# One product for the shared expert, routing weights sent earlier, and new orders of work in a transformer layer's kernel

**Trace summary.** The page is one execution under the profiler, slowest core; times in us unless marked ns, Lnnn a source line. Parts: engine busy times, 40 slices in busy tenths (PEclk is TensorE's granted clock), DMA queues, the critical chain, the costliest instruction groups (busy, mean ns, idle before and its releaser), DMA issues.

```text
span 1035.5 us, 20942 instructions
## 1 busy us (share of the span) xinstructions
PE 998.1 (96%) x5428; PEld 837.6 (81%) x5428; DVE 784.5 (76%) x2025; ACT 642.6 (62%) x1338; POOL 561.1 (54%) x634
## 2 busy tenths in 40 slices
PE   5999999999999999999999999997999999999998
PEld 4788888888888888888888888885777777777786
DVE  5777778677877777777868778775978778787764
ACT  2666666466666556666746666655766566667664
POOL 4655553555555455555445555532866566566565
PEclk9999999999999999999999999999999999999999
DMA  8100000000000000000000000004384483582580
GB/s 256 42 0 0 0 0 1 1 0 0 0 0 0 0 0 0 0 0 0 0 0 2 0 0 0 0 1 101 68 173 87 90 175 70 105 175 61 116 176 10
DMA packets 30534, 44.30 MB, mean 43 GB/s; under 512 B 3200, under 2 KB 13088, under 8 KB 30112
## 3 DMA queue, kind: packets, MB, share of 16 engines
q1 hardware_dynamic: 30496, 43.86, 18.8%
HBM read 41.23 MB, written 2.62 MB: 42 GB/s over the span
## 4 chain that ended last, share of the span: by engine, by line
PE 78%; DVE 6%; DMA 5%; ACT 4%; issue 4%; POOL 2%; SPq 0%; DVEq 0%; POOLq 0%; ACTq 0%
PE mixed L377 24%; PE turned L1332 12%; PE scores L1319 8%; PE scores L377 8%; PE scores L1324 6%; PE project L377 6%; PE scores L1320 6%; PE turned L377 6%; DMA kT_hl<-w_rows 4%; DVE probs L978 1%; DVE probs L991 1%; POOL pT_hl L591 1%; ACT scores L1225 1%; ACT pT_hl L1203 1%; DMA w_rows<-wq 1%
## 5 line engine op out<-in xcount | busy, mean ns | idle before, releaser
L492 POOL TENSOR_SCALAR probs<-probs,rtotal 128x512 f32<-128x512 f32 (+7 forms) x256 | 190.5, 748 | 180.7 <-DVE rtotal L665 179.1
L1089 ACT ACTIVATE pT_hl<-turned 128x512 fp32r<-128x512 f32 (+3 forms) x384 | 186.0, 485 | 157.2 <-PE turned L1332 157.2
L377 PE MATMUL mixed<-pT_hl,v_hl 128*128 128x512 f32 (+3 forms) x1152 | 271.4, 363 | 0.2
L591 POOL TENSOR_TENSOR pT_hl<-probs,pT_hl 128x512 fp32r<-128x512 f32 x136 | 176.3, 1300 | 117.0 <-ACT pT_hl L1203 116.6
L671 DVE TENSOR_TENSOR pT_hl<-turned,pT_hl 128x512 fp32r<-128x512 f32 (+3 forms) x384 | 210.9, 552 | 32.7 <-ACT pT_hl L1089 30.0
L377 PEld LDWEIGHTS mixed<-pT_hl,v_hl 128*128 128x128 f32 x1152 | 185.3, 190 | 22.3 <-DVE pT_hl L671 1.8
L1332 PE MATMUL turned<-eye,probs 128*128 128x128 f32 x1152 | 183.9, 273 | 0.7 <-DVE pT_hl L671 0.7
L1081 ACT ACTIVATE probs<-probs,nmax 128x512 f32<-128x512 f32 (+6 forms) x224 | 160.1, 716 | 29.8 <-DVE nmax L660 29.8
L660 DVE CUSTOM_DVE_ANT_0 probs<-scores,mask_row 128x512 f32<-128x512 f32 (+6 forms) x224 | 152.7, 684 | 32.4 <-PE scores L1324 31.9
L1332 PEld LDWEIGHTS turned<-eye,probs 128*128 128x128 f32 x1152 | 142.1, 141 | 36.4 <-DVE pT_hl L671 6.8
L1319 PE MATMUL scores<-kT_hl,qT_hl 128*128 128x512 f32 (+5 forms) x384 | 145.7, 381 | 5.7 <-issue 3.9
(11 more groups left out here) (147 smaller groups left out, 1355.4 us busy)
## 6 DMA issues: line engine op xcount, KB each, us to landing
kT_hl<-w_rows SPq DMA_DIRECT2D x16, 512.0 KB, 6.0
qT_hl<-w_rows SPq DMA_DIRECT2D x16, 512.0 KB, 10.0
wo_hl<-w_rows SPq DMA_DIRECT2D x16, 512.0 KB, 13.3
arena<-w_rows SPq DMA_DIRECT2D x16, 512.0 KB, 16.4
out_dram<-x SPq DMA_DIRECT2D x8, 256.0 KB, 5.9
x<-in_L_attn_x_dram SPq DMA_DIRECT2D x3, 512.0 KB, 7.2
w<-in_L_ffn_Wg_dram SPq DMA_DIRECT2D x1, 1024.0 KB, 6.8
w<-in_L_ffn_Wu_dram SPq DMA_DIRECT2D x1, 1024.0 KB, 7.4
```

The source lines that it names most:

```text
L377: mm = pe.matmul(to, left[a], right[c], start=first and n == 0, stop=last and n == 2)
L492: pool.tensor_scalar(probs[:, at], probs[:, at], rtotal[:, i:i + 1], 1.0, ALU.mult, ALU.mult)\
L591: pool.tensor_tensor(act_hl[:, LO, z, :], hf[:, r, :], f32(act_hl[:, HI, z, :]), ALU.subtract)\
L1089: act.activation(pT_hl[:, HI, s % RING, at], turned[s % 2][:, at], ACT.Copy).then_inc(p_high, 1)
```

**Timings so far.**

| what | value |
|---|---|
| device time, median of 3 | 1036.4 us (1036.38 to 1036.68) |
| the profiled execution | 1037.3 us, span 1035.5 us |
| TensorE busy | 998.1 us, 96% of the span |
| VectorE busy | 784.5 us, 76% |
| ScalarE busy | 642.6 us, 62% |
| GpSimd busy | 561.1 us, 54% |
| TensorE busy in the first 30 us | 17.09 us |
| TensorE busy from 30 to 700 us (attention) | 663.40 of 670 us |
| TensorE busy from 720 to 960 us (expert tiles) | 231.86 of 240 us |
| TensorE busy from 1000 us to the end | 30.49 of 36 us |

**Reference program.**

```python
h = _layernorm(x) * (1 + ca) + sa
x = x + ga * _L0_attn_ref(h, Wq, bq, Wkv, bkv, Wo)
h = _layernorm(x) * (1 + cb) + sb
# feed-forward part on h
aff = sigmoid(h @ Wr + br)
top_v, top_i = top_k(aff, 8)
w_full[token, top_i] = top_v / (sum(top_v) + 1e-09)
shared = (silu(h @ Wg_s + bg_s) * (h @ Wu_s + bu_s)) @ Wd_s + bd_s
gate = silu(einsum('th,ehi->eti', h, Wg) + bg)
up = einsum('th,ehi->eti', h, Wu) + bu
down = einsum('eti,eih->eth', gate * up, Wd) + bd
routed = einsum('te,eth->th', w_full, down)
x = x + gb * (shared + routed)
```

**Patch.** The shared expert's gate and up weights (64 columns each) now lie side by side in one weight tile, so that one product gives both; its down weights lie in partitions 64 to 127 of theirs, the experts' down biases in partitions 0 to 31. The routing weights, turned once in place of three copies, go into partitions 0 to 31 of the shared expert's hidden rows; the separate bias product and its splitting are gone. The orders of the expert tile are new, with the turn of the next tile's weights some units earlier. The first row takes the split of the key and value weights to ScalarE and GpSimd in an earlier place, and has keys ahead of values. The tails' orders are new too. In the last tile the output is scaled, turned, added and stored in two halves, and VectorE splits the last two hidden rows. The transposes of the probabilities wait for each block alone, in reverse order.

```diff
-PE_FIRST = [("x", 0), ("values", 0), ("keys", 0), ("x", 1), ("project", 0), ("project", 1), ("keys", 1), ("score", 3),
+PE_FIRST = [("x", 0), ("keys", 0), ("x", 1), ("project", 0), ("values", 0), ("keys", 1), ("score", 3), ("project", 1),
             ("score", 2), ("score", 1), ("values", 1), ("score", 0), ("score", 7)]
-DVE_FIRST = [("stats", 0), ("mod", 0), ("x", 0), ("stats", 1), ("mod", 1), ("x_low", 0), ("x", 1), ("k_sum", 0),
-             ("query", 0), ("x_low", 1), ("k_low", 0), ("query", 1), ("max", 3), ("max", 2), ("k_sum", 1),
-             ("inverse", 3), ("v_low", 0), ("max", 1), ("k_low", 1), ("inverse", 2), ("max", 0), ("inverse", 1),
-             ("inverse", 0), ("v_low", 1), ("max", 7)]
-ACT_FIRST = [("x", 0), ("x_high", 0), ("x", 1), ("k_high", 0), ("x_high", 1), ("exp", 3), ("v_high", 0), ("exp", 2),
-             ("k_high", 1), ("v_high", 1), ("wo", 0), ("exp", 1), ("exp", 0)]
-POOL_FIRST = [("rstd", 0), ("rstd", 1), ("weights", 0), ("query", 0), ("query", 1), ("norm", 3), ("weights", 1),
-              ("norm", 2), ("norm", 1), ("norm", 0), ("wo", 0)]
+DVE_FIRST = [("stats", 0), ("mod", 0), ("x", 0), ("stats", 1), ("x_low", 0), ("x", 1), ("k_sum", 0), ("mod", 1),
+             ("query", 0), ("x_low", 1), ("k_low", 0), ("k_sum", 1), ("max", 3), ("query", 1), ("max", 2),
+             ("k_low", 1), ("inverse", 3), ("inverse", 2), ("max", 1), ("v_low", 0), ("max", 0), ("v_low", 1),
+             ("inverse", 1), ("mod", 2), ("inverse", 0), ("max", 7)]
+ACT_FIRST = [("wkv", 0), ("x", 0), ("x_high", 0), ("x", 1), ("x_high", 1), ("k_high", 0), ("v_high", 0),
+             ("k_high", 1), ("exp", 3), ("exp", 2), ("v_high", 1), ("exp", 1), ("exp", 0), ("wo", 0)]
+POOL_FIRST = [("rstd", 0), ("wkv", 0), ("rstd", 1), ("weights", 0), ("query", 0), ("query", 1), ("weights", 1),
+              ("norm", 3), ("norm", 2), ("norm", 1), ("norm", 0), ("wo", 0)]
 
...
-PE_TILE = [("gate", 4), ("up", 4), ("down", 1), ("gate", 5), ("gate", 6), ("down", 2), ("up", 5), ("down", 3),
-           ("up", 6), ("x2", 0), ("gate", 7), ("down", 4), ("up", 7), ("gate", 8), ("down", 5), ("logits", 0),
-           ("up", 8), ("gate", 9), ("up", 9), ("down", 6), ("gate", 10), ("up", 10), ("gate", 11), ("down", 7),
-           ("up", 11), ("gate", 12), ("down", 8), ("down", 9), ("up", 12), ("gate", 13), ("up", 13), ("weights", 0),
-           ("gate", 14), ("up", 14), ("down", 10), ("gate", 15), ("up", 15), ("down", 11), ("gate", 16), ("down", 12),
-           ("up", 16), ("gate", 0), ("up", 0), ("gate", 1), ("down", 13), ("up", 1), ("down", 14), ("gate", 2),
-           ("down", 15), ("down", 16), ("up", 2), ("gate", 3), ("up", 3), ("down", 0), ("out", 0)]
...
+PE_TILE = [("gate", 4), ("up", 4), ("gate", 5), ("up", 5), ("down", 1), ("gate", 6), ("down", 2), ("gate", 7),
+           ("up", 6), ("x2", 0), ("gate", 8), ("down", 3), ("down", 4), ("up", 7), ("logits", 0), ("up", 8),
+           ("down", 5), ("gate", 9), ("gate", 10), ("up", 9), ("down", 6), ("gate", 11), ("down", 7), ("up", 10),
+           ("down", 8), ("gate", 12), ("up", 11), ("gate", 13), ("weights", 0), ("down", 9), ("up", 12), ("up", 13),
+           ("gate", 14), ("gate", 15), ("down", 10), ("up", 14), ("up", 15), ("down", 11), ("gate", 16), ("down", 12),
+           ("gate", 0), ("gate", 1), ("gate", 2), ("up", 0), ("down", 13), ("down", 14), ("down", 15), ("up", 1),
+           ("down", 16), ("gate", 3), ("up", 2), ("out", 0), ("up", 3), ("down", 0)]
...
-        weight3 = probs[:, 6 * HALF:6 * HALF + BLOCKS * 3 * EXPERTS].rearrange("p (k n) -> p k n", k=BLOCKS)
+        weight = probs[:, 6 * HALF:6 * HALF + BLOCKS * EXPERTS].rearrange("p (k e) -> p k e", k=BLOCKS)
         act_hl = pT_hl
         routing = peT[:, :].rearrange("p (j k e) -> p j k e", j=4, k=BLOCKS)
         lg, aff, rest, chosen = [routing[:, j] for j in range(4)]
         x2T = hT[:, :].rearrange("p (r t) -> p r t", r=2)
         x2T_hl = hT_hl[:, :, :].rearrange("p a (r t) -> p a r t", r=2)
-        weightT = v_hl[0:3 * EXPERTS, 0, :].rearrange("p (r t) -> p r t", r=2)
-        w_row = wq[0:EXPERTS, :, :].rearrange("p (r h) d -> p r (h d)", r=2)
+        hf_last = qT[:, :].rearrange("p (r t) -> p r t", r=2)
...
-                sp.dma_start(w3[:, m, PAIRS, 0:INNER], one).then_inc(ffn_in, 16)
-            sp.dma_start(w3[0:INNER, 2, PAIRS, :], Wd_s).then_inc(ffn_in, 16)
+                sp.dma_start(w3[:, 0, PAIRS, INNER * m:INNER * (m + 1)], one).then_inc(ffn_in, 16)
+            sp.dma_start(w3[INNER:, 2, PAIRS, :], Wd_s).then_inc(ffn_in, 16)
+            sp.dma_start(w3[0:EXPERTS, 2, PAIRS, :], bd).then_inc(ffn_in, 16)
             for m, (many, one) in enumerate(((bg, bg_s), (bu, bu_s))):
                 sp.dma_start(b2[:, m, 0:PAIRS], many).then_inc(ffn_in, 16)
-                sp.dma_start(b2[0:INNER, m, PAIRS:UNITS], one).then_inc(ffn_in, 16)
+                sp.dma_start(b2[INNER * m:INNER * (m + 1), m, PAIRS:UNITS], one).then_inc(ffn_in, 16)
             sp.dma_start(bds[:], bd_s).then_inc(ffn_in, 16)
             sp.dma_start(wr[:], Wr).then_inc(ffn_in, 16)
             sp.dma_start(br_rows[:], br.rearrange("(a e) -> a e", a=1).broadcast_to([P, EXPERTS])).then_inc(ffn_in, 16)
-            for c in range(3):
-                sp.dma_start(bd3[c * EXPERTS:(c + 1) * EXPERTS, :], bd).then_inc(ffn_in, 16)
...
-                sp.dma_start(w_dram[t], w_row[:, t % 2, :]).then_inc(w_stored, 16)
+                sp.dma_start(w_dram[t], hf_last[0:EXPERTS, t % 2, :]).then_inc(w_stored, 16)
...
-            store(BATCH * TILES - 1)
-            sp.wait_ge(stored, 16 * BATCH * TILES)
+            last = BATCH * TILES - 1
+            for c in range(2):
+                sp.wait_ge(out_done, last + 1 + c)
+                at = slice(last * 4 + 2 * c, last * 4 + 2 * c + 2)
+                sp.dma_start(od[:, at, :], x[:, at, :]).then_inc(stored, 16)
...
+                    elif what == "wkv":
+                        pool.wait_ge(wkv_high, 1)
+                        pool.tensor_tensor(wkv_hl[:, LO, :], wkv[:], f32(wkv_hl[:, HI, :]), ALU.subtract)\
+                            .then_inc(wkv_split, 1)
...
+                        if not more and p >= PAIRS - 1:
+                            continue
+                        split_hidden(t * UNITS + p, hf_last[:, u, :] if p == PAIRS else hf[:, (u + p) % 2, :], slot(p))
                     elif what == "rstd":
...
+            pool.wait_ge(normed, BLOCKS * BATCH * HEADS)
+            pool.memset(qT[EXPERTS:INNER, :], 0.0).then_inc(last_cleared, 1)
+            pool.wait_ge(last_cleared, 1)
...
             def weigh(b, u):
                 if u == 0:
                     dve.wait_ge(route_step, b * 4 + 4)
-                for k in range(4 * u, 4 * u + 4):
-                    last = dve.tensor_scalar(weight3[:, k, :].rearrange("p (c e) -> p c e", c=3),
-                                             chosen[:, k:k + 1, :].broadcast_to([P, 3, EXPERTS]),
-                                             top_inv[:, k:k + 1], None, ALU.mult)
-                last.then_inc(weight_done, 1)
-            def split_weight(t, r, bank=misc_ps):
-                dve.wait_ge(weight_high, t + 1)
-                dve.tensor_tensor(weightT[EXPERTS:2 * EXPERTS, r, :], bank[EXPERTS:2 * EXPERTS, :],
-                                  f32(weightT[EXPERTS:2 * EXPERTS, r, :]), ALU.subtract).then_inc(weight_split, 1)
+                at = slice(4 * u, 4 * u + 4)
+                dve.tensor_tensor(weight[:, at, :], chosen[:, at, :],
+                                  top_inv[:, at].rearrange("p (k a) -> p k a", a=1).broadcast_to([P, 4, EXPERTS]),
+                                  ALU.mult).then_inc(weight_done, 1)
...
             def hidden_of(t, p, r):
                 g = t * UNITS + p
 
-                dve.wait_ge(up_mm, g + 1)
                 dve.wait_ge(act_split, CREDIT + g - 1)
                 if p == PAIRS:
                     dve.wait_ge(silu_done, g + 1)
+                    dve.scalar_tensor_tensor(hf_last[INNER:, r, :], up_ps[r][INNER:, :], b2[INNER:, 1, p:p + 1],
+                                             gs_last[INNER:, :], ALU.add, ALU.mult).then_inc(hidden, 1)
                 else:
+                    dve.wait_ge(up_mm, t * PAIRS + p + 1)
                     dve.wait_ge(weighed, t * PAIRS + p + 1)
-                gate = gs_last if p == PAIRS else weighed_gs[:, r, :]
-                dve.scalar_tensor_tensor(hf[:, r, :], up_ps[r], b2[:, 1, p:p + 1], gate, ALU.add, ALU.mult)\
-                    .then_inc(hidden, 1)
+                    dve.scalar_tensor_tensor(hf[:, r, :], up_ps[r], b2[:, 1, p:p + 1], weighed_gs[:, r, :],
+                                             ALU.add, ALU.mult).then_inc(hidden, 1)
+            def split_last(t, u):
+                for p in (PAIRS - 1, PAIRS):
+                    full = hf_last[:, u, :] if p == PAIRS else hf[:, (u + p) % 2, :]
+                    wait_apart(dve, ffn_in, FFN_IN, (act_high, t * UNITS + p + 1))
```

(141 more changed lines are left out.)

35 lines of the change are left out of this document (4 added, 31 removed).

**Outcome.** Change in run time: -0.59%.

The changed kernel takes 1031.7 us (median of 5 runs, 1030.67 to 1032.6); the kernel before took 1036.68 us beside it (median of 5). The ratio is 0.9941, with a 95% interval of 0.9931 to 0.9952: 5 us faster, where 18 were forecast. The profiled execution of the changed kernel took 1030.86 us with a span of 1029.0 us, 6.5 us under the span of before.

A forecast was written before the change was run, and what follows sets the result against it. The prediction took TensorE to bound the kernel, busy 998.1 of 1035.5 us. Its terms, 7.4 + 7 + 2 + 1 + 1 = 18.4 us, gave 1018 us, range 1009 to 1027 us.

The forecast's parts named there:

- removed TensorE work: Expert tiles: each of eight loses one product and one bias product, 8 x 0.93 = 7.4 us.
- waits in the tiles: Expert tiles: TensorE's waits for normalised rows (4.2 us) and weighed hidden rows (3.8 us) may vanish; 7 of 8.0 us counted.
- 2 us in the first row: First row: the 2.9 us wait for split key and value weights shrinks by about 2 us, ScalarE splitting half early.
- 1 us at the end: Last tile: output in halves overlaps part of the 0.77 us scaling, last splits moved to VectorE; 1 us.
- 1 us in the attention tails: Attention tails: their new order gains 1 us, an estimate.
- Step one: Expert tiles: the new order may open small waits of its own, so 7 of 8.0 us of waits were counted.
- Step two: Expert tiles: work that vanishes from TensorE is the surest term, 7.4 us over eight tiles.
- Step three: Expert tiles: weights turned about 2.1 us earlier and VectorE without their split, so its 1.94 us standing for their transfer goes.
- The rival: Eight tiles: joint product waits for hidden rows, reordered units stall; 17 us lost against 7.4 + 2 kept, 1044 us; slower 0.04.

**Why the prediction was too high.**

The forecast was 1018 us, from 1036.4 us: 7.4 us of removed TensorE work, 7 us of waits in the tiles, 2 us in the first row, 1 us at the end, 1 us in the attention tails. Measured was 1031.7 us against 1036.68 us. The direction was right; the size was not. To see where, the forecast is spread over the stretches of the profiled execution, the removed work and the waits each to where they lay in the kernel before (an estimate from its timeline):

| stretch | forecast gain, us | measured gain, us |
|---|---|---|
| attention, up to the first expert product | 3.0 | 1.9 |
| from there to the first turn of routing weights | 2.5 | -3.1 |
| six whole tiles | 10.3 | 5.9 |
| seventh turn to the end | 2.6 | 1.8 |
| sum | 18.4 | 6.5 |

**Main cause of the measured outcome.** The gain comes in the six whole tiles, 229.78 us in place of 235.69 us, 5.9 us, beside 1.9 us won before the first expert product; it takes the new orders, since the removed products under the old orders left these tiles as long as they were. The largest part of what is missing that can be named goes with two new stalls that the new orders make. One is in the first tile, which has to split the expert weights as it goes: there TensorE reaches a gate product before GpSimd has split its weights, stands 2.19 us, and then works for 1.76 us longer than due at a granted clock of 0.50 to 0.72. With the weights split one unit further ahead alone, the kernel took 1027.4 us (ratio to the kernel before 0.9902, against 0.9941 of the changed kernel, the intervals apart). This stall is shown by that run. The other is in every second tile, which makes the routing weights for the next batch row: the turn of those weights now comes before VectorE has them, 3.1 us in three waits. With the turn three products later alone, it took 1029.2 us (ratio 0.9912), and the profiled expert part was 1.2 us shorter; the intervals of the medians touch, so the wait is shown and its price is only known as 1 to 3 us. With both, 1026.1 us. So some 5 us of the missing 13 us are shown by taking the stalls away.

**Step one that failed: the waits that the new order opens were priced at 1 us.** The forecast took 7 of the 8.0 us of TensorE's waits as won and left 1 us for "small waits of its own". They measured 3.1 us for the routing weights and 3.95 us for the late split with its slow clock, and the first tile kept a wait of 2.0 us for hidden rows where it had one of 1.5 us. The forecast speaks of a steady tile and names neither the tile that splits weights nor the one that routes. Where neither happens, its sum came out: the three of the six tiles that end without a wait for routing weights gained 4.9 us, and the forecast, spread as above, gives them 4.9 us (2.8 us of work, 2.1 us of waits). The other three gained 1.0 of 5.4 us; the three waits (3.1 us) and the slow products that the first tile's stall leaves to them (1.4 us) make up that difference.

**Step two that failed: the removed products were called the surest term, as if they shortened the run by themselves.** As work the 7.4 us are right: a product takes 0.70 us and the bias product 0.23 us. But with the old orders of the tile and the joint product the kernel took 1034.9 us, ratio 0.9972, and six whole tiles lasted 235.67 us, as long as before (235.69 us). TensorE's waits for VectorE grew from 8.0 to 13.2 us. TensorE is busy nearly all the time and yet does not alone set the pace of a tile; between it and the others a chain of activation, weighing, hidden rows and splitting runs in lock-step with two or three buffers. Under the old orders, time taken from TensorE was worth nothing in these tiles. No run kept the separate products under the new orders, so how much of the gain in the tiles the removed products add, and how much the orders alone would give, stays open.

**Step three: why the waits were to go.** They were said to go because the weights are turned earlier and VectorE then need not stand for their transfer. The waits did go: the one for normalised rows from 4.2 us to none, the one for hidden rows from 3.8 to 2.0 us. VectorE's standing for the transfer fell as said, from 15.5 to 7.5 us. But when the turn alone was put back three products, VectorE stood 20.9 us and TensorE's waits stayed nearly as short, with none for normalised rows and 3.3 us for hidden rows. So most of these waits went with the new orders of the pieces and not with the early turn; that part of the forecast was right for a reason that does not hold.

**What stays open.** With both stalls away, 6 us of the forecast are still missing in the profiled execution and 8 us in the medians. In that run the first tile is no shorter than before: from the first expert product to the same place 33.5 us, against 33.1 us. Its first products ran longer at the low clock (granted 0.50 over 712 to 716 us and 0.70 over 716 to 720 us, where the changed kernel had 0.57 and 1.00). No run separates this from the rest.

**The rival.** Slower was to come about if the joint product, which now waits for the hidden rows two units back, stalled TensorE in every tile, 17 us in all. Under the new orders no such wait is left in the steady tiles. Under the old orders a later up product waited for the shared expert's hidden rows, 2.7 us in five waits; the joint product itself did not stand. So the joint product's own wait did not show in either.

**First row, tails, end.** The first row gave more than the 2 us forecast: the same product of a later head starts at 53.42 us in place of 56.33 us, 2.9 us earlier, of which 0.6 us is the modulation weights' earlier arrival in that execution. The wait that was to shrink, 2.9 us for the split key and value weights, gave way to one of 2.5 us for the split input at nearly the same place; a later wait for the split input fell from 1.6 to 0.3 us. So the size was met partly by luck. The tails took back what they should have given: by 570 us the lead is 0.9 us (570.81 against 569.92 us), and the last tail brings it to 1.9 us at the first expert product. So 3 us were forecast for the attention part and 1.9 us came. At the end, from the start of the output's scaling to the last instruction, it is 1029.0 - 1024.69 = 4.31 us in place of 1035.5 - 1030.52 = 4.98 us: 0.7 us of the 1 us forecast.

**What to carry to other kernels.**

In a kernel whose engines follow fixed orders in lock-step, cutting work from the busiest engine pays only as far as the others' results still come in time, as here, where the cut alone left the tile as long as it was: make the cut under the old orders first, and see whether a whole period gets shorter. A piece that is moved ahead must be checked against its producer in the iterations that do more than the steady one, here the first tile and every second tile. And a stall of TensorE can have a second price in the clock of the products behind it: here a split of 1.3 us that came too late cost about 4 us.

**What the runs showed of the hardware.**

Behind a wait of TensorE of 2.03 us in the middle of dense work the granted clock fell from 1.00 to 0.50, the lower of its two levels, and it was back at 1.00 about 4 us after the first product behind the wait. Behind another wait, of 1.98 us and ending at 719.93 us of the same execution, it stayed at 1.00. In the kernel with the turn three products later, it stayed at 1.00 behind a wait of 2.53 us that ended at 720.66 us, and stood at 0.50 behind one of 2.03 us that ended at 746.73 us. So in these traces such a fall can't be read from the length of a wait alone. Windows of both, first of the changed kernel, then two of the other (columns as above, the granted clock third from the end):

```profile
720.00:724.00 4.00, 3.94 (x16) 2.94 (x17) 3.63 (x6) 3.80 (x8) 2.83 (x3) 1.00 1.06 211
...
720.66:724.00 3.34, 3.27 (x13) 2.40 (x14) 3.11 (x5) 3.15 (x6) 2.10 (x2) 1.00 1.07 215
746.73:748.00 1.27, 1.27 (x3) 1.08 (x4) 0.35 (x1) 0.91 (x2) 1.27 (x2) 0.50 0.00 0
```

The Trainium skill's page "TensorE: Matmul & The Clock Gate", under "What's actually happening", has it that the throttled state is the default, and activity releases it. The fall behind an idle stretch and the return under dense work agree with that.

One small VectorE operation took four times its length while a GpSimd operation ran beside it. The timeline of the changed kernel, VectorE's routing weights (L931) beside GpSimd's splitting (L590):

```profile
785.51 1.27 POOL L590 TENSOR_TENSOR pT_hl<-probs,pT_hl 128x512 fp32r<-128x512 f32 x1 [0.77 <-ACT pT_hl L1219]
785.84 1.09 DVE L931 TENSOR_TENSOR probs<-peT,top_inv 128x128 f32<-128x128 f32 x1
...
789.79 0.28 DVE L931 TENSOR_TENSOR probs<-peT,top_inv 128x128 f32<-128x128 f32 x1
```

The first starts 0.33 us into GpSimd's operation, lasts 1.09 us and ends 0.15 us after it; the second, with GpSimd between two operations, takes 0.28 us. It was the same in the two other tiles that route (1.09 and 1.10 us against 0.28 us). TensorE waited 0.86 us for the first, so this hold of 0.8 us makes most of that wait. The Trainium skill's page "SBUF — State Buffer", under "Who interferes with whom", has it that a VectorE instruction with two inputs from SBUF contends with a GpSimd instruction that reads SBUF. The durations agree; no run here took GpSimd's operation away to show it alone.
